# Moving layer-norm inverse roots from VectorE to GpSimd and loading fewer registers in a two-layer attention and expert kernel

**Trace summary.** How to read it: one execution, slowest core, us unless ns; L and a number is a source line. 1 busy time by engine, 2 the same in 40 slices (tenths; PEclk the granted TensorE clock), 3 DMA queues, 4 the chain that set the end, 5 groups by cost and what they waited for, 6 DMA issues and landing times.

```text
span 900.6 us, 19126 instructions
## 1 busy us (share of the span) xinstructions
PE 706.9 (78%) x6266; PEld 554.4 (62%) x6278; DVE 558.0 (62%) x1394; ACT 403.7 (45%) x720; POOL 290.9 (32%) x285
## 2 busy tenths in 40 slices
PE   5676787987753899999997999995771199889982
PEld 4323444553543789989896899985440077667771
DVE  7778586877663544757555647559788246556441
ACT  1136465666630434645545546443342054535431
POOL 7415202416158121221122122220055314423442
PEclk9789798979676899999999999996655599999997
DMA  4661301501536342526435636224032645554332
GB/s 138 125 141 40 59 1 45 151 30 48 151 109 216 110 111 40 165 43 164 128 81 154 172 53 168 40 38 164 24 120 90 212 119 123 129 118 122 59 57 40
DMA packets 68419, 92.26 MB, mean 102 GB/s; under 512 B 14442, under 2 KB 54435, under 8 KB 68348
## 3 DMA queue, kind: packets, MB, share of 16 engines
q1 hardware_dynamic: 41788, 63.37, 23.8%
q0 software_dynamic: 14592, 16.24, 10.3%
q10 hardware_dynamic: 11968, 11.72, 5.0%
HBM read 64.21 MB, written 29.87 MB: 104 GB/s over the span
## 4 chain that ended last, share of the span: by engine, by line
PE 48%; DVE 22%; issue 10%; ACT 8%; DMA 6%; ACTq 2%; POOL 2%; DVEq 0%; POOLq 0%; SPq 0%
PE ps L657 45%; DVE probs L1688 2%; DVE mx L1552 2%; DMA out_x<-keys,row_to 2%; DMA probs<-rows 2%; DVE stats L1356 2%; DVE keys L1766 2%; ACT probs L1162 1%; POOL rows L610 1%; PE ps L905 1%; DVE probs L1771 1%; ACT expo L1159 1%; ACT probs L1244 1%; DVE keys L1745 1%; ACT xln L1109 1%
## 5 line engine op out<-in xcount | busy, mean ns | idle before, releaser
L1766 DVE TENSOR_TENSOR keys<-probs,ps 128x512 f32<-128x512 f32 x122 | 82.8, 687 | 181.4 <-PE ps L657 101.1
L657 PE MATMUL ps<-keys,slot 128*128 128x256 f16 (+1 forms) x1440 | 148.5, 265 | 5.6 <-DVE keys L1745 2.9
L657 PEld LDWEIGHTS ps<-keys,slot 128*128 128x128 f16 x1440 | 128.8, 100 | 24.1 <-issue 5.7
L657 PE MATMUL ps<-keys,probs 128*128 128x256 f16 (+1 forms) x1488 | 139.2, 255 | 5.5 <-DVE probs L1366 3.8
L657 PEld LDWEIGHTS ps<-keys,probs 128*128 128x128 f16 x1488 | 124.1, 98 | 19.2 <-issue 7.5
L573 POOL DMA_INDIRECT attended<-keys,row_to x42 | 65.7, 1565 | 169.4 <-ACT keys L1253 141.1
L1240 ACT ACTIVATE probs<-ps 128x512 f32<-128x512 f32 x122 | 71.6, 598 | 69.0 <-PE ps L657 66.2
L1253 ACT ACTIVATE keys<-ps,carried 128x256 f32<-128x256 f32 x80 | 33.5, 470 | 120.9 <-PE ps L657 43.3
L1771 DVE TENSOR_TENSOR probs<-keys,probs 128x512 f16<-128x512 f32 x122 | 83.2, 687 | 3.6 <-ACT probs L1244 1.7
L1244 ACT CAST probs<-keys 128x512 f16<-128x512 f32 x122 | 74.8, 614 | 21.7 <-DVE keys L1766 21.7
L1688 DVE TENSOR_TENSOR probs<-expo,probs 128x512 f16<-128x512 f32 x80 | 62.0, 786 | 33.6 <-ACT probs L1162 33.4
(11 more groups left out here) (276 smaller groups left out, 1173.9 us busy)
## 6 DMA issues: line engine op xcount, KB each, us to landing
inbox<-in_W SPq DMA_DIRECT2D x24, 512.0 KB, 5.1
probs<-rows ACTq DMA_DIRECT2D x44, 260.0 KB, 2.8
inbox<-in_wg SPq DMA_DIRECT2D x16, 512.0 KB, 5.5
inbox<-in_wu SPq DMA_DIRECT2D x16, 512.0 KB, 4.8
inbox<-in_wd SPq DMA_DIRECT2D x16, 512.0 KB, 3.9
rows<-zeros SPq DMA_DIRECT2D x16, 260.0 KB, 2.4
x<-in_x SPq DMA_DIRECT2D x4, 512.0 KB, 6.4
q_out<-queries SPq DMA_DIRECT2D x8, 256.0 KB, 2.1
```

Source lines behind the costliest of these rows:

```text
L657: return pe.matmul(o, l, r, start=start, stop=stop, **kw)
L1766: dve.tensor_tensor(h32[:, j % 2, :], s_act[:, j % 2, :], ps[:, 2 * (j % 2) + 1, :], ALU.mult).then_inc(S(r + "_h32"), 1)
```

**Timings so far.**

- time, median of 3 runs: 907.44 us (899.75 to 909.17)
- the profiled execution: 902.42 us, span 900.6 us
- busy: TensorE, VectorE, ScalarE, GpSimd: 706.9, 558.0, 403.7, 290.9 us
- chain that ended last: TensorE, VectorE, issue, ScalarE, DMA, GpSimd: 48, 22, 10, 8, 6, 2% of the span
- first layer's attention and router: up to about 273 us
- first layer's experts: about 296 to 608 us
- second layer's attention and router: about 613 to 699 us
- second layer's experts: about 719 us to the end

**Task.**

```python
x = x + L0_xattn(layernorm(x), ctx, ctx, mask, ...)      # 16 heads of 16
x = x + L0_ffn(layernorm(x), gate_w, wg, wu, wd)
x = x + L1_xattn(layernorm(x), ctx, ctx, fside, fside, fside, ...)
x = x + L1_ffn(layernorm(x), Wg, W1, W2)

def layernorm(x, eps=1e-05):
    m = jnp.mean(x, axis=-1, keepdims=True)
    v = jnp.var(x, axis=-1, keepdims=True)
    return (x - m) / jnp.sqrt(v + eps)

def ffn(x, gate_w, ...):
    logits = x @ gate_w.T                       # 8 experts
    top_v, top_i = jax.lax.top_k(logits, 2)
    gates = softmax(top_v)
    # each token goes through its two experts; the outputs are summed with the gates
    # layer 0: silu(x @ wg.T) * (x @ wu.T) @ wd.T; layer 1: gelu(a) * b @ W2, at most 640 rows an expert
```

**Patch.** GpSimd now computes `(variance + eps) ** -0.5` with one element-wise power, for both routers' layer norms and for the second attention's; the first attention's roots stay on VectorE. GpSimd also computes the shift (`-mean * root`). VectorE computes the moments and hands them over by a semaphore. In the first layer the multiplication of the logits' difference by the root moves behind the choice; in the second layer the fourth group's moments come ahead of the first logits, and the low parts of a group's rows behind the logits of a later one. Groups 1 to 3 of the second layer have their root taken in the middle of the scatter of the group before, after four of its eight indirect stores. TensorE loads 16 registers for each expert stage in place of 24: the index of an expert's last 128-row block is taken from the register that holds the end of its full blocks.

```diff
@@ -44,7 +44,7 @@
 MAXBLK = N * TOP // BLK + E
 AHEAD = MAXBLK + 2
 TB_ROW, TB_PAD = 16, 48
-TB_FULL, TB_LAST = 64, 80
+TB_FULL = 64
 CH = 1024
 STAGES = 3
 FAR = 1 << 20
@@ -199,6 +199,7 @@
         ry = {c: sb("ry_" + c, [P, NT]) for c in ("a0", "r0", "a1", "r1")}
         nb = {c: sb("nb_" + c, [P, NT]) for c in ("a0", "r0", "r1")}
         rt = sb("rt", [P, 3 * GT])
+        var_p, minus_half, shift_p = sb("var_p", [P, 3 * GT]), sb("minus_half", [P, 3 * GT]), sb("shift_p", [P, GT])
         xln = sb("xln", [P, GT, D])
         xT = sb("xT", [P, KC, GW])
         xTr, at = part(qs1, 0, [P, KC, GW])
@@ -509,6 +510,7 @@
             ch(pool.memset(cumb[:, 0, :], 0.0))
             pool.memset(ctxR[:, :, :, :, :], 0.0).then_inc(S("v_blanks"), 1)
             ch(pool.memset(mean[:, :], 1.0 / D))
+            ch(pool.memset(minus_half[:, :], -0.5))
             ch.settle()
             pool.memset(edge[:, :, :].rearrange("p g t -> p (g t)").bitcast(F32), 0.0).then_inc(S("consts"), 1)
             pool.memset(k_main[:, :, :, :].rearrange("p b h k -> p (b h k)").bitcast(F32), 0.0).then_inc(S("k_blank"), 1)
@@ -601,11 +603,30 @@
                     add_results(l, e)
                 add_results(l, E - 1)
 
+            def power(c, t0, n):
+
+                ch(pool.tensor_scalar(var_p[:, 0:n], mv[c][:, t0:t0 + n, 1], EPS, None, ALU.add))
+                ch.settle()
+                return pool.tensor_tensor(ry[c][:, t0:t0 + n], var_p[:, 0:n], minus_half[:, 0:n], ALU.pow)
+
+            def scale_and_shift(c, g):
+
+                tg = slice(g * GT, (g + 1) * GT)
+                pool.wait_ge(S(c + "_mv"), g + 1)
+                ch(power(c, g * GT, GT))
+                ch.settle()
+                ch(pool.tensor_tensor(shift_p[:, :], mv[c][:, tg, 0], ry[c][:, tg], ALU.mult))
+                ch.settle()
+                pool.tensor_scalar(nb[c][:, tg], shift_p[:, :], -1.0, None, ALU.mult).then_inc(S(c + "_nb"), 1)
+                pool.wait_ge(S(c + "_nb"), g + 1)
+
             def scatter(l, g):
                 r = l.r
                 pool.wait_ge(S(r + "_xp"), g + 1)
                 pool.wait_ge(S(r + "_slot"), g + 1)
                 for t in range(GT):
+                    if l.n == 1 and t == 2 and g + 1 < NG:
+                        scale_and_shift("r1", g + 1)
                     for k in range(TOP):
                         pool.indirect_dma_start(
                             out=rows, out_offset=bass.IndirectOffsetOnAxis(ap=slot_s[:, g * GT + t, k:k + 1], axis=0),
@@ -635,6 +656,7 @@
 
             spread_bias()
             for g in range(NG):
+                scale_and_shift("r0", g)
                 split_rows(L[0], g)
                 scatter(L[0], g)
                 if g == 1:
@@ -646,6 +668,13 @@
             for g in range(NG):
                 number_rows(L[1], g)
             ch.settle()
+            pool.wait_ge(S("a1_mv"), 1)
+            power("a1", 0, GT).then_inc(S("a1_ry"), 1)
+            pool.wait_ge(S("a1_ry"), 1)
+            pool.wait_ge(S("a1_mv"), 2)
+            power("a1", GT, 3 * GT).then_inc(S("a1_ry"), 1)
+            pool.wait_ge(S("a1_ry"), 2)
+            scale_and_shift("r1", 0)
             for g in range(NG):
                 scatter(L[1], g)
             rest_of_experts(L[1])
@@ -945,9 +974,8 @@
                 pe.sem_inc(S(r + "_xbT_ps"), 1)
                 pe.sem_inc(S(r + "_down"), 1)
                 pe.wait_ge(S(r + "_table"), 1)
-                lasts = [pe.value_load(tb[0:1, TB_LAST + e:TB_LAST + e + 1], min_val=0, max_val=MAXBLK - 1) for e in range(E)]
                 ends = [0] + [pe.value_load(tb[0:1, e:e + 1], min_val=1, max_val=MAXBLK) for e in range(1, E + 1)]
-                full_ends = [pe.value_load(tb[0:1, TB_FULL + e:TB_FULL + e + 1], min_val=0, max_val=MAXBLK) for e in range(E)]
+                full_ends = [pe.value_load(tb[0:1, TB_FULL + e:TB_FULL + e + 1], min_val=0, max_val=MAXBLK - 1) for e in range(E)]
                 turn_block(0)
                 for e in range(E):
                     first, full_end, end = ends[e], full_ends[e], ends[e + 1]
@@ -957,7 +985,7 @@
                         with pe.Fori(first, full_end) as g:
                             one_block(g, wh, wl, BLK)
                     with pe.If(end - full_end):
-                        one_block(lasts[e], wh, wl, P)
+                        one_block(full_end, wh, wl, P)
 
             def fold_keys():
 
@@ -1359,6 +1387,18 @@
                     ch(dve.bn_aggr(mv[c][:, t0 + t, :], stats[:, t, :]))
                 ch.settle()
 
+            def moments_for_gpsimd(c, t0, n, done):
+
+                for t in range(n):
+                    ch(dve.bn_stats(stats[:, t, :], x[:, t0 + t, :]))
+                ch.settle()
+                for t in range(n):
+                    ins = dve.bn_aggr(mv[c][:, t0 + t, :], stats[:, t, :])
+                    if t < n - 1:
+                        ch(ins)
+                ins.then_inc(S(c + "_mv"), 1)
+                dve.wait_ge(S(c + "_mv"), done)
+
             def low_part_of(l, e, slot, n):
 
                 at, w = l.chunks[n][2], l.w(slot)
@@ -1592,8 +1632,6 @@
                     ch(dve.max_index(ix8[:, t, :], mx8[:, t, :], lg[:, t, :]))
                 ch(dve.tensor_tensor(dv[:, :], mx8[:, :, 1], mx8[:, :, 0], ALU.subtract))
                 ch.settle()
-                if l.n == 0:
-                    difference(l, g)
                 ch(dve.tensor_copy(idxf[:, tg, :], ix8[:, :, 0:TOP]))
                 ch.settle()
                 ch(dve.tensor_tensor(oh[:, tg, :, :], iota8[:, :].unsqueeze(1).unsqueeze(1).broadcast_to([P, GT, TOP, E]),
@@ -1605,6 +1643,9 @@
                 ch(dve.tensor_reduce(gsum[:, :], sel[:, :, :].rearrange("p t e -> p e t"), AX, ALU.add))
                 ch.settle()
                 dve.tensor_tensor(cumb[:, g + 1, :], cumb[:, g, :], gsum[:, :], ALU.add).then_inc(S(r + "_sel"), 1)
+                if l.n == 0:
+                    dve.wait_ge(S("r0_nb"), g + 1)
+                    difference(l, g)
 
             def place(l, g):
 
@@ -1671,7 +1712,6 @@
                 ch.settle()
                 ch(dve.scalar_tensor_tensor(row_of[:, :], iota[0:1, :], float(BLK), row_of[:, :], ALU.mult, ALU.add))
                 ch.settle()
-                ch(dve.tensor_scalar(tb[0:1, TB_LAST:TB_LAST + E], be, -1.0, None, ALU.add))
                 ch(dve.tensor_tensor(tb[0:1, TB_FULL:TB_FULL + E], be, room[:, :], ALU.subtract))
                 dve.tensor_tensor(tb[0:1, TB_ROW:TB_ROW + AHEAD], row_of[:, :], in_use[:, :], ALU.mult).then_inc(S(r + "_table"), 1)
                 dve.tensor_reduce(expert_of[:, :], blk_passed[:, :, :], AX, ALU.add).then_inc(S(r + "_share"), 1)
@@ -1708,9 +1748,7 @@
                         update(g - 1, 1)
                     if g and u == 12:
                         dve.wait_ge(S("a0_x"), 2 * g)
-                        moments("r0", (g - 1) * GT, GT)
-                    if g and u == 14:
-                        scale_and_shift("r0", (g - 1) * GT, GT)
+                        moments_for_gpsimd("r0", (g - 1) * GT, GT, g)
                     if g + 2 < NG and u == 18:
                         q_low(g + 2)
                 head_outputs(g, 0)
@@ -1727,8 +1765,7 @@
             moments("r0", (NG - 1) * GT, 2)
             update(NG - 1, 1)
             dve.wait_ge(S("a0_x"), 2 * NG)
-            moments("r0", (NG - 1) * GT + 2, 2)
-            scale_and_shift("r0", (NG - 1) * GT, GT)
+            moments_for_gpsimd("r0", (NG - 1) * GT + 2, 2, NG)
             choose(L[0], NG - 1)
             place(L[0], NG - 1)
             repeat_columns()
@@ -1811,6 +1848,7 @@
                 if g >= 2:
                     dve.wait_ge(S("a1_pT_ps"), g - 1)
                 dve.wait_ge(S("a1_s_ps"), g + 1)
+                dve.wait_ge(S("a1_ry"), 1 if g == 0 else 2)
                 s4 = ps[:, 2:4, 0:2 * SE].rearrange("p a (b s) -> p a b s", s=SE)
                 ch(dve.tensor_copy(lg_x[:, g % 2, :, :].rearrange("p (a b) e -> p a b e", a=2), s4[:, :, :, SK:SE]))
                 ch.settle()
@@ -1851,11 +1889,6 @@
                 ch.settle()
                 dve.wait_ge(S("a1_x"), GT * (g + 1))
 
-            def root_of_rows(g):
-
-                moments("r1", g * GT, GT)
-                scale_and_shift("r1", g * GT, GT)
-
             def gate_difference(g):
 
                 dve.wait_ge(S("r1_nb"), g + 1)
@@ -1870,29 +1903,27 @@
             coming_low_parts(0)
             dve.wait_ge(S("phi_set"), 1)
             dve.wait_ge(S("ld_x0"), 32)
-            moments("a1", 0, GT)
-            ch(inverse_root("a1", 0, GT))
+            moments_for_gpsimd("a1", 0, GT, 1)
             for g in (1, 2):
                 dve.wait_ge(S(f"ld_x{g}"), 32)
                 moments("a1", g * GT, GT)
+            dve.wait_ge(S("ld_x3"), 32)
+            moments_for_gpsimd("a1", 3 * GT, GT, 2)
             logits(0)
-            dve.wait_ge(S("ld_x3"), 32)
-            moments("a1", 3 * GT, GT)
```

(6 more changed lines are left out.)

**Outcome.** Run time went down by 1.5%.

| | before | after |
|---|---|---|
| time, median | 907.31 us (899.75 to 909.17) | 893.32 us (888.88 to 898.78) |
| ratio, 95% interval | | 0.9845 [0.9807, 0.9883], that is 14 us, 11 to 17 |
| profiled execution, span | 902.42, 900.6 us | 893.16, 891.4 us |
| VectorE, GpSimd busy | 558.0, 290.9 us | 540.2, 314.5 us |
| chain: VectorE, GpSimd | 22%, 2% | 15%, 5% |

A forecast was written before the change was run, and what follows sets the result against it. VectorE and register loads, not matrix work, were taken to set the pace where the change acts. First entry 6 us, second router and entry 8, first attention 1: sum 15, less 1 for GpSimd's power, gave 893 us, range 884 to 902.

The forecast's parts named there:

- Loads at the first expert stage: Expert entry, first layer: 24 register loads take about 16.0 us, 0.67 us each; sixteen save about 5.3 us.
- The last first-layer router: Last router before the first expert stage: its shortening moves loads and scatter by up to 0.9 us.
- Second entry: Expert entry, second layer: rows' landing decides, 3.6 us earlier, and moves with the router; 8 us in all.
- Second router: Second layer's attention and router: 1.4 us at start, 1.5 to 2 in groups 0 to 2; sum about 4.5 us.
- First attention: First layer's attention: three roots leave VectorE, busy 36.9 of 50 us; estimated gain 1 us.
- GpSimd's power: Element-wise power for the roots on GpSimd: 1 us discounted from the 15 us sum, as no row prices it.
- The several microseconds at every group that would have led to 912 us: Contrary case: power and handshakes take several microseconds on GpSimd, VectorE waits every group, stores move back; both gains eaten, 912 us.

**Why the prediction came true, and where its steps missed.**

The prediction was 893 us, 14 less than before; 893.3 was measured. The gain has two causes, and two kernels show them: 16 register loads in place of 24, alone, took the kernel from 907.5 to 898.1 us (ratio 0.9889, 0.9845 to 0.9932), and the move of the roots with the code around them, alone, to 898.9 us (0.9913, 0.9881 to 0.9945). Their sum, 18 us, is not told apart from the 14 of both together (11 to 17).

- **Loads at the first expert stage: right.** I read the 16.05 us in which TensorE idled before its first turn of rows as 24 loads of 0.67 us, so that 16 would take 10.7. With 32 loads the idle time was 21.5 us (0.69 us for each of the 8 more). In the changed kernel it was 10.3 us and ended with the rows' landing, no longer with the loads. Two other kernels with 16 loads show 8.1 and 9.3 us, but there the matmuls just ahead had a granted clock of 0.50 and 0.62 instead of 1.00, and the loads may have run beside them in part. From last moments to first turn the changed kernel took 27.1 us for 34.0: 7 us less where 6 were forecast.
- **The last first-layer router: over-sized.** Up to 0.9 us was forecast for the shorter root; from moments to table it went from 12.8 to 12.3 us. VectorE then idled 2.7 us for TensorE's logits, which came 2.6 us after the moments, where it had been 1.4 us before.
- **Second entry: right.** 8 us were forecast for the second layer's router and the loads behind it together. From the reload of x to the first turn it went from 107.6 to 99.6 us, and there too the rows' landing now ends the wait.
- **Second router: right sum, wrong shape.** I forecast 1.4 us at the start, 1.5 to 2 in each of groups 0 to 2 and a little back in group 3, 4.5 in all. Measured from the reload of x to the reciprocal in front of the first group's weighted rows, then from group to group, and last to the start of the table:

| us | to group 0 | to 1 | to 2 | to 3 | to the table | sum |
|---|---|---|---|---|---|---|
| before | 22.05 | 20.45 | 15.91 | 14.19 | 12.43 | 85.03 |
| after | 20.81 | 17.60 | 13.82 | 13.79 | 13.84 | 79.86 |
| difference | -1.24 | -2.85 | -2.09 | -0.40 | +1.41 | -5.17 |

  Groups 0 and 1 gave more, group 2 gave 0.4 only and group 3 took 1.4 back. GpSimd had become the pace: eight stores and one root fill 13.8 us, and the first store of the last three groups started at 663.2, 677.0 and 690.8 us. I had put the limit in group 3 alone. The new order of the code does not give this by itself: a kernel with the order alone took 93.6 us from reload to table in its one execution, where the kernels with GpSimd's roots took 84.1 to 84.5 and those with VectorE's 89.3 to 93.6.
- **First attention: wrong.** I forecast 1 us less, since three of the first router's roots leave VectorE while the attention runs. The step that failed is that only VectorE's load was counted. ScalarE takes the exponential of the scaled difference of the logits before it evacuates the next heads' outputs. It waited 3.74 to 3.88 us for it in three groups, where it had waited 2.56 to 2.76: 1.1 us a group. The last of these exponentials started at 247.6 us, and at 242.5 to 244.0 in the five kernels with VectorE's roots in this layer. The late scaling is not the whole reason. Put back in front of the choice, with the roots kept on GpSimd, the waits were 2.75 to 2.79 us, but the last exponential started at 247.3 us all the same: 6.28 us of subtractions on GpSimd had stood beside a VectorE operation of 7.33 us (mostly 0.69) at an earlier point than in the changed kernel, and ScalarE then waited 4.98 us for TensorE. The kernel took 890.1 us (0.9793, 0.9738 to 0.9847), not told apart from the changed kernel. With the whole first layer as before and the rest of the change kept, it took 891.8 us (0.982, 0.9775 to 0.9864): no gain and no loss of the first layer's part can be shown in the time. How the loss divides stays open. The trace of before flattered this stretch besides: it ended at 260.2 us there, and at 263.5 to 265.7 in four other kernels with the same code in it, for 266.7 in the changed kernel.
- **GpSimd's power: a guess of 1 us, not isolated by any run.** It took 1.05 us for 4 columns and 2.30 for 12. From the first operation to the shift it is 2 us, against 2.5 on VectorE, and 3.9 us from moments to shift where GpSimd was still in its stores. The several microseconds at every group that would have led to 912 us did not come.
- **That the total was hit to the microsecond is in part luck.** The first attention lost where a microsecond was forecast as won. Against that stand gains that the sum held too low: the first entry (7 us for 6), and the second router, which is 7 to 9 us shorter than in the kernels where VectorE stalled for 2 to 3 us, for 4.5 forecast. The balance is argued from single traces and not measured; the two traces themselves differ by 9.2 us, not 14.

**What to carry to other kernels.**

Register loads are in no busy row: look for "issue" in front of the first instruction behind them, in the chain of waits, and count them. Taking work off a busy engine gives what its next waiter waited for, and only until the engine that receives the work is full: add up that engine's own period first. Before a small operation is moved behind a longer one, see which in-order queue waits for its result in each group, not in the last one alone. And when such a wait is taken away again, look at a mark further on: here three waits shrank by 1.1 us each and the mark behind them stood at the same time.

**What the runs showed of the hardware.**

- A register load from SBUF by TensorE's sequencer costs 0.6 to 0.7 us (from 24 to 32 loads, 0.69 us each at the first entry and 0.59 at the second).
- Element-wise operations on GpSimd can hold one on VectorE for their whole length: beside GpSimd's 6.28 us for three subtractions of 128x1024 a VectorE subtraction of 128x512 took 7.33 us, where the same instruction mostly takes 0.69. Such a pair stands in all eight traces; why, no run here tests.
- GpSimd's power costs by the column:

```profile
621.81 2.30 POOL L610 TENSOR_TENSOR ry_a<-var_p,minus_half 128x12 f32<-128x12 f32 x1
...
641.06 0.20 POOL L618 TENSOR_TENSOR shift_p<-mv_r,ry_r 128x4 f32<-128x4 f32 x1
```

  1.04 us for 4 columns and 2.30 for 12, beside 0.20 for a multiplication of 4. The Trainium skill's page "GPSIMD Engine Reference", section "Engine selection", prefers VectorE for element-wise work and puts GpSimd at about half its speed with two inputs; by the rows a multiplication of 128x4 took 0.20 us against 0.16 on VectorE, so the factor is not seen at this size. An addition and the power replaced eleven VectorE operations here.
- ScalarE idled 5.95 to 8.11 us at its last head outputs in six of the eight traces, and VectorE 2.06 to 3.34 us at one instruction of the second router in three, on something that the profile calls remote. The two traces without either are the changed kernel with the early scaling and the kernel before. The cause stays open.
